# Second attention of a decoder block: maxima as extra rows of the query stack, masks by 64-row matmuls, loop written out

## What was changed

Each bank of scores, by query or by key, now begins with two matmuls of 64 partitions that write the mask, and no pick matmuls follow. The scores by key contract 51 rows instead of 48: the key stack (stack[1]) is filled with ones once, and six new DMAs per tile write the three parts of the negated maxima, for each half, into rows 48 to 50 of the query stack (stack[0]). These DMAs are issued in step t for tile t-3, ahead of the context and of tile t-1's terms. The turning of the maxima needs two matmuls instead of 16, its three parts are 64 columns wide, and some of the work is moved by a bank or to the next step. The loop is written out.

```diff
-MAXIMA = 64
-THIRD = 96
-WAY = (0, 1, 2, 0)
+PARTS = 3
+ONES = ROWS + PARTS
...
-    top = sb("b_top", [P, SLOTS, KB, 2, HP])
-    top_bd = sb("top_bd", [P, SLOTS, KB, 32])
+    top = sb("b_top", [P, SLOTS, 64])
+    tops = top[:, :, 0:32].rearrange("p s (n h k) -> p s n h k", n=2, k=KB)
...
-    def mask_of(b):
+    def mask_of(b, half):
         if b < HP:
-            return c["band_in_16"][:].rearrange("p (u s c) -> p u s c", u=2, s=2)
-        return (c["band_0_16"] if b == HP else c["band_3_16"])[:].rearrange("p (u c) -> p u c", u=4)
+            return c["band_in_16"][half].rearrange("p (u s c) -> p u s c", u=2, s=2)
+        return (c["band_0_16"] if b == HP else c["band_3_16"])[half].rearrange("p (u c) -> p u c", u=4)
...
-    LATE = 5
+    LATE = 6
...
     def sync_steps(sp):
         def body(t, turn, s0):
+            if isinstance(t, int) and t == 1:
+                sp.wait_ge(ones_set, 1)
+            if live(t, 3):
+
+                i, s = t - 3, (s0 - 3) % SLOTS
+                want_alone(sp, less2, i + 1, passed)
+                for g in range(2):
+                    for j in range(PARTS):
+                        row = 64 * g + ROWS + j
+                        sp.dma_start(stack[0][row:row + 1, s, :, :, :].rearrange("o n h (k q) -> o (n h k) q", q=64),
+                                     less[64 * g:64 * g + 32, s, j, :]).then_inc(less_in[s], 16)
             if live(t, 3):
...
-        def scores(n, b, s, ps, left, right):
-
+        def scores(n, b, s, ps, left, right, rows):
+
+            for g in range(2):
+                half = slice(64 * g, 64 * g + 64)
+                pe.matmul(masked_out(ps[half], b), c["identb_16"][half, half], mask_of(b, half), start=True, stop=False, skip_group_check=True)
             for hp, kb, col, tok, w in units(b):
                 for g in range(2):
-                    r = slice(64 * g, 64 * g + ROWS)
+                    r = slice(64 * g, 64 * g + rows)
                     m = pe.matmul(ps[64 * g:64 * g + 64, col:col + w], left[r, s, n, hp, 64 * kb:64 * kb + 64],
                                   right[r, s, n, hp, tok:tok + w], start=False, stop=False, skip_group_check=True)
             return m
@@ -707,23 +722,22 @@
...
-            if u == 0 and live(t, 3):
+            if u == 1 and live(t, 3):
 
                 i, s = t - 3, (s0 - 3) % SLOTS
-                pe.wait_ge(top_bd_done, i + 1)
+                pe.wait_ge(max_done, BOTH * (i + 1))
 
                 want(pe, rden_done, 4 * (i - 1))
-                for qb in range(KB):
-                    for j in (2, 3):
-                        m = pe.matmul(ps_c[32 * j:32 * j + 32, 64 * qb:64 * qb + 64], top_bd[:, s, qb, :], c["ident2"][:],
-                                      start=True, stop=True)
-                m.then_inc(shift_ps, 1)
+                for g in range(2):
+                    half = slice(64 * g, 64 * g + 64)
+                    m = pe.matmul(ps_c[half, 0:64], top[half, s, :], c["less"][half, :], start=True, stop=True)
+                m.then_inc(less_ps, 1)
...
-            if u == 6 and live(t, 4):
+            if u == 7 and live(t, 4):
                 weighted(t - 4, (s0 - 4) % SLOTS, 1)
...
-            if u == 7 and live(t, 4):
+            if u == 8 and live(t, 4):
...
-            if u == 11 and live(t, 3):
-                weighted(t - 3, (s0 - 3) % SLOTS, 0)
+            if u == 0 and live(t, 4):
+                weighted(t - 4, (s0 - 4) % SLOTS, 0)
...
-                    pe.matmul(masked_out(ps, b), c["identb_16"][:], mask_of(b), start=True, stop=False, skip_group_check=True)
-                    scores(u // BANKS, b, s, ps, stack[0], stack[1]).then_inc(s_done, 1)
+                    scores(u // BANKS, b, s, ps, stack[0], stack[1], ROWS).then_inc(s_done, 1)
                 lag, n, b = by_key(t, u)
                 if live(t, lag):
 
                     i, s = t - lag, (s0 - lag) % SLOTS
                     e = BOTH * i + BANKS * n + b
-                    if isinstance(t, int) and t == 3 and n == 0 and b == 0:
-                        pe.wait_ge(band_set, SLOTS)
                     if n == 0 and b == 0:
-                        pe.wait_ge(shift1, 2 * (i + 1))
-                        pe.wait_ge(shift2, i + 1)
+                        pe.wait_ge(less_in[s], 96 * (tile_turn(turn, s0, lag) + 1))
                     want(pe, exp_done, e - 1)
-                    ps = ps_t[b % 2]
-                    for j, (hp, kb, col, tok, w) in enumerate(units(b)):
-                        pe.matmul(ps[:, col:col + w], c["pick_16"][:, n * HP + hp, :], shift[:, s, WAY[kb], tok:tok + w],
-                                  start=(j == 0), stop=False, skip_group_check=True)
-                    scores(n, b, s, ps, stack[1], stack[0]).then_inc(t_done, 1)
+                    scores(n, b, s, ps_t[b % 2], stack[1], stack[0], ONES).then_inc(t_done, 1)
...
-            if live(t, 4):
-                copy_o(t - 4, 0)
...
-                if u == 1 and live(t, 3):
-
-                    act.wait_ge(shift_ps, t - 3 + 1)
-                    nc.scalar.copy(shift_head[MAXIMA:], ps_c[MAXIMA:, 0:D]).then_inc(shift0, 1)
+                if u == 2 and live(t, 3):
+
+                    i, s = t - 3, (s0 - 3) % SLOTS
+                    act.wait_ge(less_ps, i + 1)
+                    want(act, less_in[s], 96 * tile_turn(turn, s0, 3))
+                    nc.scalar.copy(less[:, s, 0, :], ps_c[:, 0:64]).then_inc(less0, 1)
...
-                    act.wait_ge(shift_r, i + 1)
-                    want(act, shift2, i)
-                    nc.scalar.copy(shift_tail[THIRD:], shift_rest[THIRD:]).then_inc(shift1, 1)
-
-                    want(act, t_done, BOTH * (i - 2))
-                    nc.scalar.copy(shift[MAXIMA:THIRD, s], threefold(shift_rest[MAXIMA:THIRD])).then_inc(shift1, 1)
+                    act.wait_ge(less_r, i + 1)
+                    nc.scalar.copy(less[:, s, 1, :], less_rest[:]).then_inc(less1, 1)
+                if u == 1 and live(t, 4):
+                    copy_o(t - 4, 0)
...
-            if u == 1 and live(t, 3):
+            if u == 2 and live(t, 3):
 
                 i, s = t - 3, (s0 - 3) % SLOTS
-                dve.wait_ge(shift0, i + 1)
-                want(dve, shift1, 2 * i)
-                nc.vector.scalar_tensor_tensor(out=shift_rest[MAXIMA:], in0=shift_head[MAXIMA:], scalar=c["less_first"][MAXIMA:],
-                                               in1=ps_c[MAXIMA:, 0:D], op0=ALU.mult, op1=ALU.add).then_inc(shift_r, 1)
+                dve.wait_ge(less0, i + 1)
+                want(dve, less1, i)
+                nc.vector.tensor_tensor(less_rest[:], ps_c[:, 0:64], less[:, s, 0, :], ALU.subtract).then_inc(less_r, 1)
...
-                dve.wait_ge(shift1, 2 * i + 1)
-                want(dve, t_done, BOTH * (i - 2))
-                nc.vector.tensor_tensor(shift[THIRD:, s], threefold(shift_rest[THIRD:]), threefold(shift_tail[THIRD:]), ALU.subtract).then_inc(shift2, 1)
+                dve.wait_ge(less1, i + 1)
+                nc.vector.tensor_tensor(less[:, s, 2, :], less_rest[:], less[:, s, 1, :], ALU.subtract).then_inc(less2, 1)
...
-            if u >= 8 and live(t, 4):
-
-                i, n, half = t - 4, (u - 8) // 2, (u - 8) % 2
+            quarter = (u - 9) if u >= 9 else 3
+            if (u >= 9 and live(t, 4)) or (u == 0 and live(t, 5)):
+
+                i, n, half = (t - 4 if u >= 9 else t - 5), quarter // 2, quarter % 2
...
-            if live(t, 2):
-                i, s = t - 2, (s0 - 2) % SLOTS
-                dve.wait_ge(max_done, BOTH * (i + 1))
-                for r in (0, 16):
-                    m = nc.vector.tensor_tensor(
-                        top_bd[:, s, :, r:r + 16].rearrange("p k (x g) -> p k x g", g=2),
-                        top[:, s, :, :, :].rearrange("p k n (h o) -> p k (n h) o", o=1).broadcast_to([P, KB, 8, 2]),
-                        c["minus_half_rows"][:].rearrange("p (a b g) -> p a b g", a=1, b=1).broadcast_to([P, KB, 8, 2]), ALU.mult)
-                m.then_inc(top_bd_done, 1)
...
+def unrolled(body, lags):
+
+    for t in range(AHEAD_STEPS, TILES + lags):
+        body(t, t // SLOTS, t % SLOTS)
...
+            eng.memset(stack[1][:], 1.0).then_inc(ones_set, 1)
+            eng.memset(top[:], 0.0)
...
-                run_steps(pe, tensor_steps(pe), LAGS, head=3, first=AHEAD_STEPS)
+                unrolled(tensor_steps(pe), LAGS)
```

More of the change, by code:

```diff
@@ L41, in want_alone, with run_steps @@
     eng.sem_inc(passed, 1)
-def run_steps(eng, body, lags, head=2, first=0):
+def run_steps(eng, body, lags, head=2):
     last = TILES // SLOTS
-    for t in range(first, SLOTS * head):
+    for t in range(SLOTS * head):
         body(t, t // SLOTS, t % SLOTS)
@@ L487, in ctx_attention @@
     stats_ready = sb("stats_ready", [1, 1])
-    shift = sb("shift", [P, SLOTS, 3, D], BF16)
     scratch = nc.dram_tensor("qk_terms", [SLOTS, 2, 16, TERMS, D2, D], BF16, kind="Internal").ap()
-    top = sb("b_top", [P, SLOTS, KB, 2, HP])
```

(56 more changed lines are left out.)

## The program it belongs to

```python
# mask: the normalised x, (32, 64, 256); H = 8 heads of d = 8; local_size = 64
x = jnp.transpose(mask, (0, 2, 1))                 # 256 positions of 64 features
q, k, v = jnp.split(x @ w_in.T + b_in, 3, axis=-1)
scores = jnp.einsum('bqhd,bkhd->bhqk', q, k) / jnp.sqrt(d)
band = jnp.abs(idx[:, None] - idx[None, :]) <= local_size
scores = jnp.where(band[None, None], scores, neg)
attn = jax.nn.softmax(scores, axis=-1)
o = jnp.einsum('bhqk,bkhd->bqhd', attn, v).reshape(n, t, e) @ w_out.T + b_out
y = jax.nn.relu(jnp.transpose(o, (0, 2, 1))) * encodings
out = jnp.einsum('nit,io->not', y, w_ct) + b_ct[None, :, None]
```

## The kernel as it stood

| | before |
|---|---|
| median of 3 runs | 648.3 us (643.69 to 650.12) |
| profiled execution, its time | 638.26 us |
| profiled execution, its span | 636.5 us |
| TensorE (PE) busy | 574.2 us, 90% |
| VectorE (DVE) busy | 452.0 us, 71% |
| ScalarE (ACT) busy | 254.9 us, 40% |
| mean granted clock of TensorE | 0.946 |

### Its profile

One profiled execution on the slowest core, in us unless ns is written; L12 is line 12 of the kernel. 1 busy time (PEld: TensorE's weight loads), 2 busy tenths in 40 slices (PEclk: granted clock), 3 DMA queues, 4 the chain that ended last, 5 costly groups with the idle time before them and its releaser, 6 DMA issues. The chain is left out here.

```text
span 636.5 us, 15047 instructions
## 1 busy us (share of the span) xinstructions
PE 574.2 (90%) x5694; PEld 328.7 (52%) x5694; DVE 452.0 (71%) x919; ACT 254.9 (40%) x521; POOL 222.8 (35%) x258
## 2 busy tenths in 40 slices
PE   3789898989768999999999999899999999887888
PEld 1345554545455455556555555455556555443366
DVE  3778988889856547788777877588788774325653
ACT  1033333232531234556455644454555456332300
POOL 4776675767431101132122211212232113353610
PEclk9779999999987569999999999899999999998989
DMA  6500000000024534524452445244524300000002
GB/s 192 177 18 10 16 10 16 9 7 2 0 71 90 98 75 93 108 68 78 84 100 68 90 80 95 55 85 80 109 60 84 76 10 2 2 0 2 1 33 100
DMA packets 65696, 37.45 MB, mean 59 GB/s; under 512 B 7164, under 2 KB 64544, under 8 KB 65632
## 3 DMA queue, kind: packets, MB, share of 16 engines
q1 hardware_dynamic: 65632, 36.56, 25.9%
HBM read 21.86 MB, written 14.68 MB: 57 GB/s over the span
## 5 line engine op out<-in xcount | busy, mean ns | idle before, releaser
L976 DVE TENSOR_REDUCE b_top<-b_ps_s 128x2 f32<-128x384 f32 (+1 forms) x192 | 113.4, 592 | 75.8 <-PE b_ps_s L689 74.4
L851 ACT ACTIVATE b_prob<-b_ps_t 128x384 f32<-128x384 f32 (+1 forms) x192 | 101.1, 527 | 103.4 <-PE b_ps_t L689 98.9
L689 PE MATMUL b_ps_s<-stack 48*64 48x128 bf16 (+1 forms) x1024 | 75.1, 248 | 0.0
L679 POOL TENSOR_TENSOR on<-oT,b_rden 128x256 f32<-128x256 f32 x32 | 23.7, 741 | 144.1 <-DVE b_rden L964 144.1
L689 PE MATMUL b_ps_t<-stack 48*64 48x128 bf16 (+1 forms) x1024 | 72.9, 242 | 0.0
L806 PE MATMUL b_ps_t<-shift,pick 128*128 128x128 bf16 (+1 forms) x512 | 70.2, 240 | 0.0
L964 DVE RECIPROCAL b_rden<-b_ps_c 128x128 f32<-128x128 f32 x64 | 59.8, 943 | 4.8 <-PE b_ps_c L741 4.4
L187 POOL TENSOR_TENSOR kTm<-qkT,c_hmask 128x1024 f32<-128x1024 f32 x32 | 60.1, 1900 | 4.5 <-ACT qkT L334 4.5
L689 PEld LDWEIGHTS b_ps_s<-stack 48*64 48x64 bf16 x1024 | 35.0, 109 | 35.2 <-issue 19.4
L650 POOL TENSOR_TENSOR split<-rest,split 128x512 bf16<-128x512 f32 x16 | 18.5, 1157 | 88.8 <-ACT split L866 71.4
L689 PEld LDWEIGHTS b_ps_t<-stack 48*64 48x64 bf16 x1024 | 34.1, 107 | 27.9 <-issue 21.4
(11 more groups left out here) (177 smaller groups left out, 973.8 us busy)
## 6 DMA issues: line engine op xcount, KB each, us to landing
qk_terms<-split SPq DMA_DIRECT2D x192, 64.0 KB, 2.1
stack<-qk_terms SPq DMA_DIRECT2D x64, 192.0 KB, 4.2
xres<-in_x SPq DMA_DIRECT2D x16, 128.0 KB, 2.1
enc<-in_ctx SPq DMA_DIRECT2D x16, 128.0 KB, 4.7
out<-x_out SPq DMA_DIRECT2D x8, 256.0 KB, 2.2
c_w<-in_w SPq DMA_DIRECT2D x3, 384.0 KB
c_wqk<-in_wqk SPq DMA_DIRECT2D x1, 512.0 KB, 3.8
c_pick<-in_pick SPq DMA_DIRECT2D x1, 512.0 KB
```

Source lines behind the costliest of these rows:

```text
L689: m = pe.matmul(ps[64 * g:64 * g + 64, col:col + w], left[r, s, n, hp, 64 * kb:64 * kb + 64], right[r, s, n, hp, tok:tok + w], start=False ...
L851: nc.scalar.activation(prob[:, n, start[b]:start[b] + cols[b]], ps_t[b % 2][:, 0:cols[b]], ACT.Exp, scale=float(D2) ** -0.5).then_inc(exp_ ...
L976: nc.vector.tensor_reduce(dst, src, AX.X, ALU.max).then_inc(max_done, 1)
```

## Measured

The kernel now needs 15.8% more time.

The kernel after takes 747.8 us (median of 10 runs, 741.78 to 754.04) against 646.3 us before (10 runs, 638.8 to 650.12): 1.158 times as long, with a 95% interval of 1.153 to 1.163. The direction was forecast, the size was not: 668 us were forecast, with 700 as the upper bound.

A forecast was written before the change was run, and what follows sets the result against it. The prediction took a loop through SyncE's queue, closed by the wait for the maxima, as the bound: 648 + 35 for about 14 longer steps - 13 given back = 670 us. It forecast 668 us, with 8 chances in 10 for 625 to 700.

The forecast's parts named there:

- the right circle: Second attention, through SyncE's queue: maxima, six issues, context, writes, stack, next scores; 24.4 us a tile, about 2.5 us more each.
- the drain: End of the kernel, with no more stacks to load: claimed to give back about 10 us.
- the loop's turn: Turn of the step loop, which the change writes out: claimed to give back 3 us.
- one chain: The single path forecast to set the pace, through SyncE's queue from stack to maxima to next stack: 24.4 us a tile.
- The prediction's way to the other side: Maxima's parts within 3.5 us, issues 0.3 us each, 20 us or less a tile: about 615 us; faster by over 1%: 0.26.
- TensorE's saving: TensorE in the second attention: 64-row masks and 14 fewer turning matmuls bring its work to 14 to 16 us a tile.
- stack's first issue to the maxima's issue: Stack's issues 2.3 us, about 3.5 until the last lands, about 5 from stack to the maxima's last part.
- maxima's issues and context, to the first write: SyncE's queue: six issues at about 0.5 us make 3 us, the context 0.4.
- writes and the wait for them: SyncE's queue: writes of tile t-1 take 8.5 us (7.5 at best), the wait for their landing 1.7.
- The 5 us: Way from the stack to the last part of the maxima, about 5 us, estimated from the step's order.
- The pace of before: Second attention before the change: about 21.9 us a tile, between the first writes of two tiles, with TensorE setting it.

## Looking back

### Why the direction was right and the size wrong

**The step that failed.** The prediction had the right circle and priced it too low: it held that the loop takes 24.4 us a tile against 21.9 before, 2.5 us more in each of 14 steps (+35), and that the drain and the loop's turn give back 13. Measured were 27.6 against 20.8, 6.9 more in each of 14 steps (+96), and the two ends cost 13.6 more. (The terms add up to 670 us; 668 was the forecast.)

**The main cause.** The change makes SyncE's queue wait for the maxima of tile t-3 before it may issue the writes of tile t-1. That closes a loop: the stack lands, the step's first scores run, the maxima are turned and split, six DMAs are issued, then the 12 writes, then the stack of the next tile. Nothing in the loop overlaps with itself, so its length is the pace: 27.6 us a tile after, 20.8 before, over 14 steps, +96 of the 109.6 us of span. The wait alone, added to the kernel before with all else left as it was, made it 708.1 us (one run), against 643.7 on the same chip. The kernel after, with its six DMAs fed from a constant so that nothing waits for the maxima, took 605.6 us, 0.941 of before.

**What stands right behind it.** The prediction had one chain; there are two. With the six DMAs in ScalarE's queue, the loop through SyncE is gone, and the kernel still takes 693.6 us, 23 to 24 us a tile: TensorE stands about 3.9 us in each step until the maxima's rows have landed (27.0 us in seven steps) and then works at about half clock for some 5 us. So of the 142 us between the kernel after and the one without the dependence, 54 go when SyncE's wait is taken out first, and the other 88 with the trip of the maxima (with ScalarE's own time for the issues, not separated). It follows, though no run tries it, that a better order in SyncE's queue would not by itself have made the change pay. The prediction's way to the other side, 615 us, held that quicker parts and issues would open the loop; it did not ask for what TensorE would wait at u = 6.

**TensorE's saving is real.** The prediction put its work at 14 to 16 us a tile; without the dependence it is busy 15.6 us a tile. With the masks of 64 rows on the query side alone, and the loop written out, the kernel before goes to 0.955; written out only, to 0.984. The scores begin 0.11 us behind a mask of 64 rows in place of 0.21 behind one of 128. The Trainium skill says in "TensorEngine Tiling (Array Packing)", Key Properties, that a change of the tiling mode drains TensorE. The two gaps agree with that, and their difference makes about 0.1 us a change, an estimate. In the pace less of it shows: with 24 changes fewer a tile (two in each of 12 banks) a tile took 19.33 us in place of 20.75, 0.06 us for each.

**The terms of the sum that were mis-sized.**

| part of the loop | forecast | measured, mean of 14 tiles |
|---|---|---|
| stack's first issue to the maxima's issue | 2.3 + 3.5 + 5 = 10.8 us | 13.1 us |
| maxima's issues and context, to the first write | 3 + 0.4 = 3.4 us | 4.8 us |
| writes and the wait for them | 8.5 + 1.7 = 10.2 us | 9.7 us |
| sum | 24.4 us | 27.6 us |

- The first row is the largest error. In 13 of the 14 tiles (the first, at 10.2 us, lies still in the first attention) it is 13.3 us: 6.2 from the stack's first issue to TensorE's first score, where 5.8 were forecast, and 7.1 from there to the maxima's issue, where 5 were. The 5 us were estimated from the order of the step. TensorE comes out of its wait at half clock, and the first weighted sum, moved by the change to u = 0 and so into this way, takes 2.36 us there in place of 1.29. With the wait filled by 34 matmuls of 256 columns whose results nobody reads the way was 5.67 us in 12 of 13 tiles. So about 1.4 us are the lower clock, 0.7 a way that was estimated too short even at full clock, and 0.4 the stack's landing. The filled kernel was only 13 us faster, 0.9 us a tile: its first score came 6.7 us behind the stack's first issue in place of 6.2, in part because in 7 of the 13 tiles the filling matmuls ended behind the stack and held TensorE themselves.
- Six issues take 3.7 us and more, 0.6 each, not 0.5; with the context and the steps between them 4.8 us.
- The pace of before was taken from 402.27 to 424.18, 21.9 us. The mean of 14 steps is 20.8, and 9 of them lie between 20.3 and 21.1: the one that was taken was longer. Over 14 steps this hid 15 us, and the loop's own 3.2 us 45 more.
- The drain was to give back 10 us and the loop's turn 3. The loop's turn is inside the 14 steps (one step of 24.05 us before); outside them nothing was given back, and the two ends cost 13.6 us more than before (the profiled execution of before was 8 us quicker than its median, and where in it these 8 us lie is not known). After the last writes the maxima of two more tiles still make their trip (issues at 612.9 and 633.3 us), and the end takes 5.6 us longer. The first write starts 8.0 us later; GpSimd's fill of the key stack with ones, 5.2 us inside the first attention, is in the kernel after and in the three runs made from it, which start these writes at 203.3 to 203.5 us, while the three runs made from the kernel before start them at 194.6 to 197.8. That points to the fill, but no run takes it out alone.

### What to carry to other kernels

Before a wait is put into a queue that issues in order, follow what stands behind it: if any of that feeds, one step later, the work which the wait is for, the sum of the whole circle is the pace, however little each engine has to do. Then look for the next chain too, by asking what the engine that reads the data does until they land: here taking the wait out of one queue left a second chain that was only 4 us a tile shorter. And when a forecast makes the busiest engine wait, take its work behind the wait at the lower clock.

### What the runs showed of the hardware

- TensorE came back from short waits at the lower clock: behind waits of 4.65 and 3.88 us in one step of the kernel after the granted clock was 0.50 for 4.5 and 5.8 us, and the 32 matmuls of a weighted sum took 2.36 us there. With 34 matmuls that nobody reads in the first wait the same 32 took 1.29.
- A DMA of 4 KB costs the issuing queue as much as one of 64 KB: 3.71 us for six (0.62 each) against 7.6 to 8.9 us for twelve (0.63 to 0.74), and four of 192 KB took 1.86 us (0.47 each). ScalarE's queue paid the same, 3.73 us for six. The Trainium skill says in "DMA: Bandwidth & Descriptors", Rules for kernel authors, that issuing from several engines saves only the sequencer's issue time. The trace with the six issues moved to ScalarE agrees: from issue to landing it was 1.9 us (median) where it was 1.8 from SyncE, and SyncE was rid of its 3.7 us, which ScalarE paid.
